# Mask and constants loaded from ScalarE's queue in a two-layer conditioned attention kernel

### Which function is being tuned?

```python
# layer 0: attention, its output normalised, then modulated
q, k, v = proj(Wq), proj(Wk), proj(Wv)
scores = einsum('bhsd,bhtd->bhst', q, k) * scale
scores = where(mask, -inf, scores)          # mask: 64 x 64, for all sequences
out = einsum('bhst,bhtd->bhsd', softmax(scores), v) ... @ Wo.T
xn = out / sqrt(mean(out * out) + EPS) * rms_scale
shift, sc = split(silu(conditioning) @ Wc.T + bc)
x = x + xn * (1 + sc) + shift
# layer 1: g = t @ gw.T + gb, b = t @ bw.T + bb, norm(x) = g * x * inv_rms + b
x = x + attention(norm1(x)); x = x + swiglu(norm2(x))
```

### What was edited?

The load of the mask and the three loads of the constants are issued by ScalarE. The mask is the first entry of ScalarE's program; the constants stand behind the conversions of q0 and v0, ahead of the copies of the first keys. The semaphores and the destinations are the same.

```diff
 @block.sync
             load_w("k0")
             load_xT(0)
-            load_mask()
             load_w("q0")
             load_w("v0")
-            load_consts()
             load_w("o0")
 @block.scalar
+            def load_mask():
+                act.dma_start(mask_u8[:], a_in["mask"]).then_inc(mask_landed, 16)
+
+            def load_consts():
+                act.dma_start(cond_in, a_in["cond"]).then_inc(consts_landed, 16)
+                act.dma_start(rows_in, a_in["rows"].partition_broadcast(NB)).then_inc(consts_landed, 16)
+                act.dma_start(modb[:], a_in["modb"]).then_inc(consts_landed, 16)
+
+            load_mask()
             input_hi(0)
             weight_hi("q0")
             weight_hi("v0")
+            load_consts()
             copy_keys(0)
             copy_queries(0)
             condition()
```

More of the change, by code:

```diff
@@ L293, in load_w @@
                     .then_inc(w_landed[n % NSTAGE], 16)
[L295 to L301, removed]
             def store_mods():
```

### Where does the old version spend its time?

How to read it: one execution, slowest core, us unless ns; L and a number is a source line. 1 busy time by engine, 2 the same in 40 slices (tenths; PEclk the granted TensorE clock), 3 DMA queues, 4 the chain that set the end, 5 groups by cost and what they waited for, 6 DMA issues and landing times.

```text
span 336.8 us, 11445 instructions
## 1 busy us (share of the span) xinstructions
PE 320.6 (95%) x4764; PEld 307.1 (91%) x4764; DVE 244.2 (73%) x425; ACT 208.4 (62%) x449; POOL 177.5 (53%) x199
## 2 busy tenths in 40 slices
PE   6997969998999999999999999999999999999995
PEld 6887759988899999999998999999999999999995
DVE  4587675967787999896878859878379796356333
ACT  3883976997687576665775765763666554433221
POOL 4014679954236586467567443758615747225331
PEclk9997999999999999999999999999999999999999
DMA  7748444222012002010020000000010000000000
GB/s 193 218 128 245 153 140 124 69 65 66 3 36 95 0 4 94 3 35 2 2 95 2 33 1 3 4 33 0 2 34 2 5 2 31 2 2 33 0 33 31
DMA packets 11475, 17.04 MB, mean 51 GB/s; under 512 B 1568, under 2 KB 5664, under 8 KB 11424
## 3 DMA queue, kind: packets, MB, share of 16 engines
q1 hardware_dynamic: 11424, 16.31, 15.8%
HBM read 14.14 MB, written 2.16 MB: 48 GB/s over the span
## 4 chain that ended last, share of the span: by engine, by line
PE 86%; DVE 5%; issue 4%; DMA 1%; ACT 1%; POOLq 0%; POOL 0%; SPq 0%; DVEq 0%; ACTq 0%
PE ps L1576 63%; PE ps L1694 7%; PE ps L1681 5%; PE ps L1723 3%; PE ps L1755 2%; PE ps L1708 2%; PE ps L1669 2%; DVE xs_row L1194 1%; DMA w_stage<-in_weights 1%; DVE row_max L1132 1%; PE ps L1734 1%; DVE w_stage L1222 1%; DVE probs L1140 1%; PE ps L1596 1%; ACT w_stage L750 1%
## 5 line engine op out<-in xcount | busy, mean ns | idle before, releaser
L1576 PE MATMUL ps<-ff_hi,w_hi 128*128 128x256 f32 x256 | 72.8, 284 | 0.0
L1576 PE MATMUL ps<-ff_hi,w_lo 128*128 128x256 f32 x256 | 72.1, 282 | 0.0
L1576 PE MATMUL ps<-ff_lo,w_hi 128*128 128x256 f32 x256 | 72.1, 282 | 0.0
L468 POOL TENSOR_TENSOR h_lo<-w_stage,h_hi 128x512 fp32r<-128x512 f32 x31 | 40.4, 1303 | 54.9 <-ACT h_hi L757 54.8
L462 POOL TENSOR_TENSOR probs<-probs,inv_row 128x512 f32<-128x512 f32 x40 | 42.9, 1086 | 28.5 <-DVE inv_row L1153 28.4
L1132 DVE TENSOR_REDUCE row_max<-ps 128x8 f32<-128x512 f32 x64 | 42.0, 681 | 13.2 <-PE ps L1681 13.1
L1576 PEld LDWEIGHTS ps<-ff_hi,w_hi 128*128 128x128 f32 x256 | 48.2, 188 | 0.2
L1576 PEld LDWEIGHTS ps<-ff_hi,w_lo 128*128 128x128 f32 x256 | 48.2, 188 | 0.0
L1576 PEld LDWEIGHTS ps<-ff_lo,w_hi 128*128 128x128 f32 x256 | 48.2, 188 | 0.0
L701 ACT ACTIVATE probs_T<-ps 128x512 f32<-128x512 f32 x64 | 36.3, 596 | 15.8 <-PE ps L1694 15.6
L1140 DVE SCALAR_TENSOR_TENSOR probs<-row_max,ps 128x512 f32<-128x512 f32 x64 | 42.6, 681 | 1.4 <-PE ps L1694 0.6
(11 more groups left out here) (107 smaller groups left out, 837.0 us busy)
## 6 DMA issues: line engine op xcount, KB each, us to landing
w_stage<-in_weights SPq DMA_DIRECT2D x20, 256.0 KB, 3.6
mod_tile<-mod_rows_dram SPq DMA_DIRECT2D x32, 128.0 KB, 3.0
x_T<-in_xT SPq DMA_DIRECT2D x8, 256.0 KB, 2.8
x_row<-in_x SPq DMA_DIRECT2D x8, 256.0 KB, 2.8
out<-x SPq DMA_DIRECT2D x7, 256.0 KB, 2.1
x<-in_cond SPq DMA_DIRECT2D x1, 392.0 KB, 5.9
out<-x SPq DMA_DIRECT2D x2, 128.0 KB, 1.7
x<-in_rows SPq DMA_DIRECT2D x1, 96.0 KB, 6.1
```

The costliest lines, as they stand in the source:

```text
L468: pool.tensor_tensor(h_lo[q % 2][:], h_T[q % 2], h_hi[q % 2][:], ALU.subtract)\
L1576: mm = pe.matmul(dst, x, y, start=first and n == 0, stop=last and n == len(terms) - 1, skip_group_check=True)
```

### How fast was the old version?

| What | Before |
| --- | --- |
| Median of 2 runs | 338.34 us (337.24 to 339.44) |
| Profiled execution, its time | 338.58 us |
| Profiled execution, its span | 336.8 us |
| TensorE matmul busy | 320.6 us, 95% |
| TensorE weight load busy | 307.1 us, 91% |
| VectorE busy | 244.2 us, 73% |
| ScalarE busy | 208.4 us, 62% |
| GpSimd busy | 177.5 us, 53% |
| Mean granted clock | 0.994 |
| DMA | 17.04 MB, mean 51 GB/s |

### What was predicted before the run?

TensorE, busy 95% of the span, was taken to bound the kernel. First chain 0.5 to 0.7 us earlier, constants wait 1 to 2.5, less about 0.7 slack: about +0.6, giving 338.9 us, range 336.6 to 341.8.

### What happened to the run time?

The kernel now needs 1.9% more time.

The changed kernel took 345.86 us (median of 11 runs, 342.97 to 346.92) against 339.36 us for the kernel before (10 runs beside them, 337.24 to 342.42). The ratio is 1.0186, 95% interval 1.0142 to 1.0230: slower by about 1.9%. The profiled execution took 345.37 us, with a span of 343.6 us. In what follows medians are of all runs, ratios leave out the runs more than 1.5% above the fastest of their kernel, and of the one profile whose clock was lowered over its whole span (0.843, with the next weights held back) only the loads are read.

The account below looks back on a forecast made before the run.

Parts of the forecast that it names:

- nothing later absorbs a delay: To the end of the kernel: the delay of about 0.6 us is kept, since TensorE has no idle time.
- the queries would start 0.5 to 1.3 us earlier: In the opening: query weights issued 0.47 us earlier, so the queries' products on TensorE start 0.5 to 1.3 us earlier.
- the 0.5 to 0.7 us: Gain counted for TensorE's first chain, which was to run 0.5 to 0.7 us earlier.
- the sum: First chain 0.5 to 0.7 us earlier, constants wait of 1 to 2.5, less about 0.7 slack: about +0.6 us.
- ScalarE's 1.57 us of issuing would be covered: Ahead of the key copy: issuing takes about 1.56 us, copies end about 0.7 us later, value products mostly cover it.
- The constants' arrival: Ahead of ScalarE's tanh: constants issued at about 8 to 9.5 us, expected to arrive at 12 to 13.5 us.
- a wait of 1 to 2.5 us: Behind the late constants: ScalarE's tanh, value copy, next conversions and input split come 1 to 2.5 us later.
- about 0.7 us of slack: At TensorE's second chain: slack of about 0.7 us taken off the wait for the constants.
- The waiting part: The forecast's whole net cost in the opening, about +0.6 us, kept to the end.
- The keys were forecast to start at 16 to 17.5 us: TensorE's second chain: its products, which started at 15.96 us before, were expected at 16 to 17.5 us.

Follow-up runs that it names:

- the filler: The changed kernel with ten products of the identity with itself in TensorE's gap ahead of the modulation products: 342.75 us.
- the extra copies: The kernel before, all loads in place, with nine added copies of the identity on ScalarE ahead of the tanh: 345.63 us.

### Why was the prediction wrong?

The prediction was 338.9 us, 0.6 us more than before, range 336.6 to 341.8; the median was 345.86 us against 339.36 us. About 1 us of the 7 us between forecast and median is the start: the forecast counted from 338.34 us, the median of two runs. The rest is the change, +6.5 us in place of +0.6.

**Main cause.** The three constant loads are issued 3.6 us later (the last at 7.92 in place of 4.28 us) and need about as long as before (6.1 against 6.7 us). ScalarE's tanh runs at 14.08 in place of 11.04 us, and TensorE, which had no wait there, idles 2.5 us ahead of the modulation products. Behind that idle time its clock stood at half from about 15.8 to 22.6 us. The products started 1.7 us later (the first scores before the wait had ended 0.8 us earlier), and the halved clock stretched the sixteen small modulation products from 1.90 to 3.59 us and the second chain's keys from 1.62 to 2.86 us, 2.9 us together. The two make nearly all of the 4.8 us by which the keys end late; about 2 us more come later, 1.3 of them in another stretch at half clock at 53 us. Three runs show the late tanh as the cause: with only the tanh late, all loads in place and a wait of 3.5 us, the kernel took 345.63 us against 338.81; with only the mask moved 339.12 against 339.43; with useless products in most of the idle time, and the constants at least as late, 342.75 us.

**The share of the clock.** The clock varied from run to run. Of 25 runs of the kernel before, six at a mean granted clock near 0.995 took 337.6 us on average, ten near 0.990 took 339.4 and eight near 0.985 took 341.6: about 2 us for each 0.005. The mean clock of all 25 was 0.989; that of the twelve runs of the change 0.980. The runs' averages are 339.8 and 345.4 us; by that scale some 3.8 of the 5.6 us between them are clock and the other 2 us or so are waiting. This split is worked out, not measured by itself. The stretch at 53 us goes with the late tanh, as far as one profile of each kernel can tell: the same twelve products took 2.78 to 2.93 us in the four full-clock profiles in which TensorE waited for the tanh (the change, the constants late from SyncE's queue, the filler, the extra copies), and 1.63 to 1.68 us in the three in which it did not (the kernel before, the mask alone, the constants first on ScalarE's queue). The waits just ahead of them, 1.5 and 1.0 us, are in all seven, so why the clock fell there in four only is open.

**Point by point.**
- That TensorE bounds the kernel and nothing later absorbs a delay held: the lag at 57 us, 6.8 us, is the lag at the end.
- That the queries would start 0.5 to 1.3 us earlier held: 7.49 in place of 8.18 us. But the 0.5 to 0.7 us were then credited to the sum. They are worth nothing, as TensorE next stops for the constants: work done earlier ahead of a wait only lengthens the wait.
- That ScalarE's 1.57 us of issuing would be covered held, and more than forecast: the key copy was expected about 0.7 us later and came 0.27 us earlier than before. With the constants late from SyncE's queue, and no issuing on ScalarE, most of the loss was there as well (344.05 us), and they came at 13.9 us. The Trainium skill, page "DMA: Bandwidth & Descriptors", section "Issuing engines are not separate DMA queues", says that transfers started by different engines run on the same 16 DMA engines and interleave, and that starting them from several engines saves sequencer time alone. The arrivals, 14.1 us from one queue and 13.9 us from the other, agree.
- The constants' arrival, 12 to 13.5 us, was too early by half a microsecond; 14.05 us was measured. The forecast gave them about 4 us from issue (at 8 to 9.5 us) to arrival in place of the 6.7 us of the kernel before, as only 0.49 MB was left beside the weights. It was 6.1 us, and 5.2 us even with the two competing weight loads held back; that they were issued sooner than forecast, the last at 7.92 us, hid most of this miss.
- The step that failed is the sum: first chain 0.5 to 0.7 us earlier, a wait of 1 to 2.5 us, less about 0.7 us of slack, and no term for the clock. The missing clock term is the larger part: the products behind the wait took 2.9 us longer at half clock, and twelve products at 53 us 1.3 us more. The kernel before shows such a fall: behind a stop of 2.37 us at 25.04 us its products of 128x256 took 0.41 us in place of 0.28. The waiting part came out at 1.7 us, not 0.6. The constants let the tanh start 3.0 us later, and the slack was larger than forecast and stood elsewhere: before, VectorE's silu ended at 11.69 us and its reader, the modulation products, started at 13.09 us, 1.4 us later. Behind these products there is none, as TensorE goes from them straight to the keys; and the gain on the queries is not taken off. The keys were forecast to start at 16 to 17.5 us. With the modulation products at full clock (2.9 us) they would have started at about 17.7 us; they started at 19.52 us.
- The Trainium skill, page "TensorE: Matmul & The Clock Gate", section "What's actually happening", ties the clock to "how busy the PE has been recently". The run with useless products in the wait agrees as far as it goes: the clock was 1.00 from 16 to 17 us, where it was 0.50 with the change.

What stays open: why the change lies 1.8 us above the kernel with the same lateness from SyncE's queue (four runs). In the profiles the half clock began at 15.8 us with the change and at about 17.5 us there, which is worth 1.6 us in the modulation products; whether that is chance is not known.

### What carries over to other kernels?

Ask of a load that is moved when it will arrive, by its old time from issue to arrival, and which instruction of the bounding engine stands behind its first reader in program order; a cheap issue slot is no reason to issue a needed load later. Here a wait of 2 to 3 us on TensorE is to be priced with the products behind it at half clock, and time gained ahead of such a wait is not counted. Putting the load at the very front is no way out if it then displaces what TensorE needs first: with the constants first on ScalarE's queue the query weights landed 2.5 us later and the kernel took 342.97 us, 3.5 us more than before.

### What was not expected of the hardware?

- The constants' loads took about as long whoever issued them and wherever they stood: the last of them, 4 KB, 6.7 us (before), 6.1 (the change), 7.3 (the change with filler products on TensorE), 6.4 (late from SyncE's queue), 6.8 (first on ScalarE's queue), and 5.2 with the following weights held back.
- Waits of 2.3 to 3.5 us were followed by half clock, but a fall also came at about 17 us in the run with only the mask moved, with no wait over 0.3 us between the first keys and there. The mean clock of one and the same kernel, the one before, lay between 0.979 and 0.995 in 25 runs, with times from 336.35 to 343.05 us.
